# Gate rows loaded earlier and subtracted inside the product that spreads them, weights loaded ahead of the second input, call lists and PSUM banks in another order

## The edit

The two gate rows are loaded as two partitions instead of one row of 512 numbers, right behind the first quarter of the first weights. VectorE no longer subtracts them: GpSimd makes a tile with +1 in the first row and -1 in the second, and the product with it, now of two rows deep, spreads the difference. On TensorE this product stands before the first transposition instead of after the third first-layer product. The third quarter of the weights is issued ahead of the second X. 5 dummy matmuls instead of 10 stand behind the first transposition. ScalarE makes its warm call, which loads the table, and the widened identity later. Call lists of all four engines and the bank of nearly every product are in another order. The diff, with the middle of the long call lists left out:

```diff
@@ -91,20 +91,19 @@
 NBANK = 8
 
 PSUM_FILLS = [
-    [("T", 0), ("L1", 0, 1), ("L1", 0, 3), ("BC", 0), ("X", 0, 1), ("PX", 0, 0), ("HP", 0), ("G", 1, 0), ("G", 1, 1),
-     ("T", 4)],
-    [("L1", 0, 0), ("L1", 0, 2), ("L1", 1, 0), ("L2", 0, 1, 1), ("L1", 1, 2), ("DT", 0), ("L2", 1, 0, 1),
-     ("DEC", 0, 1, 0), ("DT", 1), ("PX", 0, 1), ("Y", 0, 1), ("SUM", 1)],
-    [("WG",), ("L2", 0, 0, 1), ("T", 2), ("X", 0, 0), ("X", 1, 1), ("PX", 1, 0), ("CPT", 1), ("Y", 1, 1),
-     ("O", 1, 1), ("L2", 2, 0, 0), ("L1", 3, 3)],
-    [("T", 1), ("L2", 0, 0, 0), ("L2", 1, 0, 0), ("SUM", 0), ("DEC", 0, 0, 1), ("G", 0, 1), ("CPT", 0), ("Y", 0, 0),
-     ("O", 0, 0), ("DEC", 1, 0, 0), ("L1", 2, 1), ("L1", 3, 0), ("L1", 3, 2), ("L2", 3, 1, 0)],
-    [("L1", 1, 1), ("L2", 1, 1, 0), ("G", 0, 0), ("DEC", 0, 1, 1), ("DEC", 1, 0, 1), ("PX", 1, 1), ("T", 5),
-     ("L1", 3, 1)],
-    [("L2", 0, 1, 0), ("L1", 1, 3), ("L2", 1, 1, 1), ("DEC", 0, 0, 0), ("T", 3), ("X", 1, 0), ("MS", 0, 1),
-     ("SB", 1), ("L1", 2, 0), ("HP", 1), ("L1", 2, 3), ("MS", 1, 0), ("MS", 1, 1), ("L2", 2, 1, 1), ("L2", 3, 0, 1)],
-    [("SB", 0), ("BC", 1), ("MS", 0, 0), ("O", 0, 1), ("DEC", 1, 1, 1), ("L1", 2, 2), ("O", 1, 0), ("L2", 2, 0, 1)],
-    [("DEC", 1, 1, 0), ("Y", 1, 0), ("L2", 2, 1, 0), ("L2", 3, 0, 0), ("L2", 3, 1, 1)],
+    [("WG",), ("L2", 0, 1, 0), ("BC", 0), ("L2", 1, 0, 1), ("SUM", 0), ("DEC", 0, 1, 1), ("G", 1, 0), ("O", 0, 0),
+     ("PX", 1, 1), ("O", 1, 0), ("L2", 2, 0, 0), ("L2", 3, 0, 1)],
+    [("T", 0), ("L1", 0, 1), ("T", 1), ("L1", 1, 1), ("L1", 1, 2), ("L2", 1, 1, 0), ("DEC", 0, 0, 0), ("BC", 1),
+     ("SB", 1), ("DEC", 1, 0, 0), ("L1", 3, 2)],
+    [("L1", 0, 0), ("L1", 0, 2), ("L2", 0, 0, 0), ("L2", 0, 1, 1), ("L1", 1, 3), ("L2", 1, 1, 1), ("DEC", 0, 0, 1),
+     ("T", 3), ("CPT", 0), ("PX", 0, 1), ("O", 0, 1), ("DEC", 1, 0, 1), ("L1", 2, 1), ("L1", 2, 0), ("L1", 3, 0),
+     ("L1", 3, 1), ("L2", 3, 0, 0)],
+    [("L1", 0, 3), ("L2", 0, 0, 1), ("T", 2), ("DT", 0), ("DEC", 0, 1, 0), ("DT", 1), ("HP", 0), ("Y", 0, 1),
+     ("MS", 0, 0), ("MS", 0, 1), ("SUM", 1), ("DEC", 1, 1, 1), ("L1", 2, 2), ("MS", 1, 0), ("T", 5), ("L1", 3, 3)],
+    [("L1", 1, 0), ("L2", 1, 0, 0), ("X", 0, 1), ("G", 1, 1), ("CPT", 1), ("Y", 1, 1), ("O", 1, 1), ("L2", 2, 1, 1)],
+    [("X", 0, 0), ("G", 0, 0), ("X", 1, 0), ("DEC", 1, 1, 0), ("L2", 3, 1, 0)],
+    [("SB", 0), ("PX", 1, 0), ("HP", 1), ("Y", 1, 0), ("L2", 2, 1, 0), ("L2", 3, 1, 1)],
+    [("G", 0, 1), ("PX", 0, 0), ("Y", 0, 0), ("X", 1, 1), ("T", 4), ("L1", 2, 3), ("MS", 1, 1), ("L2", 2, 0, 1)],
 ]
 
 
@@ -141,9 +140,9 @@
         ident, ident4 = cst[:, K_ID:K_ID + P], sb("ident4", 4 * P)[:, :]
         bo, bias_row = sb("bo", NEXP * D), sb("bias_row", NEXP * D, F32R)
         ones_rows = sb("ones_rows", P, F32R)
-        wg_row, wgr = sb("gprod", NEXP * D), sb("wgr", D)
-        gprod = [wg_row[:, t * D:(t + 1) * D] for t in range(TPS)]
-        ones, ones_row = sb("ones", 1), sb("ones_row", P)
+        wg_rows, wgr = sb("gprod", NEXP * D), sb("wgr", D)
+        gprod = [wg_rows[:, t * D:(t + 1) * D] for t in range(TPS)]
+        ones, sign_rows = sb("ones", 1), sb("sign_rows", P)
 
 
 
@@ -244,8 +243,8 @@
             "wo_in", "consts_in", "biases_in", "gate_in", "stored"))
         wa_split, wi_split = ([sem(f"{w}_{part}_done") for part in ("hi", "lo")] for w in ("wa", "wi"))
         wb_hi_done, wb_lo_done = sem("wb_hi_done"), [sem(f"wb_lo{e}_done") for e in range(NEXP)]
-        ones_set, ones_rows_set, ident_set, gate_row_set, ident4_set, wo_scaled = (sem(n) for n in (
-            "ones_set", "ones_rows_set", "ident_set", "gate_row_set", "ident4_set", "wo_scaled"))
+        ones_set, ones_rows_set, ident_set, signs_set, ident4_set, wo_scaled = (sem(n) for n in (
+            "ones_set", "ones_rows_set", "ident_set", "signs_set", "ident4_set", "wo_scaled"))
         bias_cleared, bias_hi_done, bias_set = (sem(n) for n in ("bias_cleared", "bias_hi_done", "bias_set"))
         ln = {e: sem(f"norm_{e}") for e in ("bn", "mv", "veps", "rstd", "shift0", "shift", "xn", "xn_act", "xhi")}
         ff = {e: sem(f"ffn_{e}") for e in ("dot", "masks", "hhi", "hlo", "hlo_pool")}
@@ -279,7 +278,8 @@
             g.affine_select(ident, ones_rows[:, :].bitcast(F32), [[-1, P]], ALU.is_equal, 0.0, base=0,
                             channel_multiplier=1).then_inc(ident_set, 1)
             g.memset(bo[:, :], 0.0).then_inc(bias_cleared, 1)
-            g.memset(ones_row[0:1, :], 1.0).then_inc(ones_set, 1)
+            g.affine_select(sign_rows[0:NEXP, :], ones_rows[0:NEXP, :].bitcast(F32), [[0, P]], ALU.is_equal, -1.0, base=0,
+                            channel_multiplier=1).then_inc(signs_set, 1)
             g.memset(cpt[:, :], 0.0).then_inc(ones_set, 1)
 
         def pe_warm(pe, n):
@@ -337,17 +337,12 @@
             w = st_wo.rearrange("p (q d) -> p q d", q=NQ)
             g.tensor_tensor(w, w, prm[:, Q_NW:Q_NW + NQ].unsqueeze(2).broadcast_to([P, NQ, D]), ALU.mult).then_inc(wo_scaled, 1)
 
-        def dve_gate_row(v):
-
-            v.wait_ge(s_wg, 16)
-            v.tensor_tensor(wg_row[0:1, 0:D], wg_row[0:1, 0:D], wg_row[0:1, D:2 * D], ALU.subtract).then_inc(gate_row_set, 1)
-
         def pe_gate_rows(pe):
 
             dst, done = fill(pe, "WG")
-            pe.wait_ge(ones_set, 4)
-            pe.wait_ge(gate_row_set, 1)
-            pe.matmul(dst[:, 0:D], ones_row[0:1, :], wg_row[0:1, 0:D], start=True, stop=True).then_inc(done, 1)
+            pe.wait_ge(signs_set, 1)
+            pe.wait_ge(s_wg, 16)
+            pe.matmul(dst[:, 0:D], sign_rows[0:NEXP, :], wg_rows[0:NEXP, 0:D], start=True, stop=True).then_inc(done, 1)
 
         def act_gate_rows(a):
             src, done = filled(a, "WG")
@@ -887,7 +882,7 @@
             if s:
                 filled(a, "Y", s - 1, 1)
             if s == 0:
-                a.wait_ge(ones_set, 5)
+                a.wait_ge(ones_set, 4)
             for q in range(NQ):
                 ins = a.activation(cpt[by_pair(q), q * P:(q + 1) * P], src[by_pair(q), 0:P], ACT.Copy)
             ins.then_inc(done, 1)
@@ -992,7 +987,7 @@
             sp.dma_start(stage_ab[:, first:Q_END + (p + 1) * n_wa // NPAIR], wa[p]).then_inc(s_wa[p], 16)
 
         def sp_gate(sp):
-            sp.dma_start(wg_row[0:1, :], wg).then_inc(s_wg, 16)
+            sp.dma_start(wg_rows[0:NEXP, 0:D], wg).then_inc(s_wg, 16)
 
         def sp_bias(sp):
             sp.wait_ge(bias_cleared, 1)
@@ -1024,11 +1019,11 @@
         def _(sp):
             sp_x(sp, 0)
             sp_wa(sp, 0)
+            sp_gate(sp)
             sp_wa(sp, 1)
+            sp_wa(sp, 2)
             sp_x(sp, 1)
-            sp_wa(sp, 2)
             sp_wa(sp, 3)
-            sp_gate(sp)
             sp_bias(sp)
             sp_wb(sp, 0)
             sp_wb(sp, 1)
@@ -1047,200 +1042,200 @@
         def _(pe):
             for n in range(0, 22):
                 pe_warm(pe, n)
+            pe_gate_rows(pe)
             pe_turn(pe, 0)
-            for n in range(22, 32):
+            for n in range(22, 27):
                 pe_warm(pe, n)
             pe_first(pe, 0, 0)
             pe_first(pe, 0, 1)
             pe_first(pe, 0, 2)
-            pe_gate_rows(pe)
             pe_turn(pe, 1)
             pe_first(pe, 0, 3)
+            pe_first(pe, 1, 0)
             pe_first(pe, 1, 1)
-            pe_first(pe, 1, 0)
+            pe_second(pe, 0, 1, 0)
             pe_second(pe, 0, 0, 0)
-            pe_second(pe, 0, 1, 0)
             pe_second(pe, 0, 1, 1)
             pe_second(pe, 0, 0, 1)
             pe_second(pe, 0, 0, 2)
             pe_second(pe, 0, 0, 3)
             pe_second(pe, 0, 1, 2)
             pe_second(pe, 0, 1, 3)
...
             pe_pair(pe, 0, 'X', 0)
+            pe_second(pe, 1, 0, 1)
+            pe_second(pe, 1, 1, 2)
             pe_second(pe, 1, 0, 2)
-            pe_second(pe, 1, 0, 1)
-            pe_pair(pe, 0, 'X', 1)
-            pe_second(pe, 1, 1, 2)
             pe_second(pe, 1, 0, 3)
             pe_second(pe, 1, 1, 3)
+            pe_pair(pe, 0, 'X', 1)
             pe_sums(pe, 0)
+            pe_decay(pe, 0, 0, 1)
             pe_decay(pe, 0, 1, 0)
             pe_decay(pe, 0, 0, 0)
-            pe_decay(pe, 0, 0, 1)
+            pe_decay(pe, 0, 1, 1)
             pe_pair(pe, 0, 'G', 0)
...
-            pe_first(pe, 3, 3)
+            pe_second(pe, 3, 0, 0)
             pe_second(pe, 3, 1, 0)
-            pe_second(pe, 3, 0, 0)
+            pe_second(pe, 3, 1, 1)
             pe_second(pe, 3, 0, 1)
-            pe_second(pe, 3, 1, 1)
             pe_second(pe, 3, 0, 2)
+            pe_second(pe, 3, 1, 2)
             pe_second(pe, 3, 0, 3)
-            pe_second(pe, 3, 1, 2)
             pe_second(pe, 3, 1, 3)
...
         def _(a):
-            act_warm(a)
-            act_ident4(a)
             act_wa_hi(a, 0)
             act_xt_hi(a, 0)
+            act_warm(a)
             act_wa_hi(a, 1)
             act_wa_hi(a, 2)
             act_hidden(a, 0, 0)
+            act_bias_hi(a)
```

(211 more changed lines are left out.)

60 lines of the change are left out of this document (20 added, 40 removed).

## The program it belongs to

```python
def _L0_ffn_ref(x, Wg, W0a, b0a, W0b, b0b, W1a, b1a, W1b, b1b):
    scores = jax.nn.softmax(jnp.einsum('bsh,eh->bse', x, Wg), axis=-1)
    top_expert = jnp.argmax(scores, axis=-1)
    h0 = jax.nn.gelu(jnp.einsum('bsh,fh->bsf', x, W0a) + b0a, approximate=False)
    out0 = jnp.einsum('bsf,hf->bsh', h0, W0b) + b0b
    h1 = jax.nn.relu(jnp.einsum('bsh,fh->bsf', x, W1a) + b1a)
    out1 = jnp.einsum('bsf,hf->bsh', h1, W1b) + b1b
    mask0 = (top_expert == 0).astype(x.dtype)[..., None]
    return out0 * mask0 + out1 * (1.0 - mask0)
...
    # _L0_attn_ref, on the normed x
    zxbcdt = jnp.einsum('bld,di->bli', hidden_states, W_in)
    # gate, xBC, dt; a causal convolution of 4 taps and silu on xBC; dt = softplus(dt + dt_bias)
    # h = h * exp(dt * A) + (dt * x) B ;  y = h C  + D_skip * x, over the sequence
    y = y * _silu(gate)
    y = y * jax.lax.rsqrt(jnp.mean(y * y, axis=-1, keepdims=True) + EPS) * norm_w
    return jnp.einsum('bld,do->blo', y, W_out)
...
x = x + 0.5 * _L0_ffn_ref(_layernorm(x), ...)
x = x + _L0_attn_ref(_layernorm(x), ...)
x = x + 0.5 * _L0_ffn_ref(_layernorm(x), ...)
```

## Baseline

| what | value |
| --- | --- |
| time, median of 3 runs | 101.7 us (101.59 to 106.55) |
| profiled execution, span of the slowest core | 100.1 us (cores 99.0 to 100.1) |
| TensorE matmul busy | 95.2 us, 95% |
| VectorE busy | 74.9 us, 75% |
| ScalarE busy | 64.7 us, 65% |
| GpSimd busy | 38.5 us, 39% |
| chain that ended last | PE 86%, DMA 8%, SPq 2% |
| granted TensorE clock | 0.997 to 1.000 on every core |

### Profiler output for the unedited kernel

The page is one execution under the profiler, slowest core; times in us unless marked ns, Lnnn a source line. Parts: engine busy times, 40 slices in busy tenths (PEclk is TensorE's granted clock), DMA queues, the critical chain, the costliest instruction groups (busy, mean ns, idle before and its releaser), DMA issues.

```text
span 100.1 us, 2183 instructions; the slowest of 8 cores (99.0 to 100.1 us)
## 1 busy us (share of the span) xinstructions
PE 95.2 (95%) x764; PEld 86.5 (86%) x764; DVE 74.9 (75%) x202; ACT 64.7 (65%) x128; POOL 38.5 (39%) x53
## 2 busy tenths in 40 slices
PE   5999799999999999999999999999999999999990
PEld 3769689999999999999796889898968999999980
DVE  0468499468693999999998999999966557167831
ACT  6142899969457948979859798799874002278300
POOL 7120200645519054899964352684042430000000
PEclk9999999999999999999999999999999999999999
DMA  1989999400000000000000000000000000001111
GB/s 45 198 249 307 297 287 278 168 0 0 3 0 7 3 0 0 0 0 7 0 0 0 0 10 0 0 0 3 7 0 0 0 0 0 7 0 52 52 42 63
DMA packets 2720, 5.21 MB, mean 52 GB/s; under 512 B 275, under 2 KB 1427, under 8 KB 2710
## 3 DMA queue, kind: packets, MB, share of 16 engines
q1 hardware_dynamic: 2710, 5.08, 17.5%
HBM read 4.56 MB, written 0.52 MB: 51 GB/s over the span
## 4 chain that ended last, share of the span: by engine, by line
PE 86%; DMA 8%; SPq 2%; issue 1%; ACT 1%; DVE 0%
PE bank L268 56%; DMA stage_ab<-in_wa 8%; PE bank L959 7%; PE bank L909 4%; PE bank L799 4%; PE bank L442 3%; PE bank L544 2%; PE bank L836 2%; PE bank L905 2%; PE bank L784 1%; SPq L992 1%; SPq L988 1%; PE bank L951 1%; ACT hidf L512 1%; PE bank L870 1%
## 5 line engine op out<-in xcount | busy, mean ns | idle before, releaser
L268 PE MATMUL bank<-wb_hi,hid_hi 128*128 128x256 f32 x64 | 18.1, 282 | 0.0
L268 PE MATMUL bank<-wb_lo,hid_hi 128*128 128x256 f32 x64 | 17.9, 280 | 0.0
L268 PE MATMUL bank<-wb_hi,hid_lo 128*128 128x256 f32 x64 | 17.9, 280 | 0.0
L512 ACT ACTIVATE hidf<-bank,stage_ab 128x256 f32<-128x256 f32 x32 | 13.2, 468 | 4.1 <-PE bank L268 2.8
L268 PE MATMUL bank<-xt_hi,wa_hi 128*128 128x256 f32 x64 | 13.3, 289 | 0.7 <-ACT hidf L512 0.7
L629 DVE SCALAR_TENSOR_TENSOR acc<-bank,stage_ab,acc 128x255 f32<-128x255 f32 (+5 forms) x30 | 13.8, 472 | 0.1
L268 PE MATMUL bank<-xt_lo,wa_hi 128*128 128x256 f32 x64 | 12.8, 281 | 0.0
L268 PE MATMUL bank<-xt_hi,wa_lo 128*128 128x256 f32 x64 | 12.7, 279 | 0.0
L525 DVE TENSOR_TENSOR hid_lo<-hidf,hid_hi 128x512 fp32r<-128x512 f32 x14 | 9.6, 686 | 3.5 <-ACT hid_hi L519 3.5
L268 PEld LDWEIGHTS bank<-wb_lo,hid_hi 128*128 128x128 f32 x64 | 12.1, 188 | 0.0
L268 PEld LDWEIGHTS bank<-wb_hi,hid_hi 128*128 128x128 f32 x64 | 12.0, 188 | 0.0
(11 more groups left out here) (131 smaller groups left out, 220.0 us busy)
## 6 DMA issues: line engine op xcount, KB each, us to landing
stage_ab<-in_wb SPq DMA_DIRECT2D x2, 512.0 KB, 7.9
stage_ab<-in_wa SPq DMA_DIRECT2D x3, 256.0 KB, 7.6
stage_io<-in_win SPq DMA_DIRECT2D x1, 640.0 KB, 9.9
X<-in_x SPq DMA_DIRECT2D x2, 256.0 KB, 4.5
stage_io<-in_win SPq DMA_DIRECT2D x2, 256.0 KB, 10.7
stage_io<-in_wout SPq DMA_DIRECT2D x1, 512.0 KB, 11.3
out<-X SPq DMA_DIRECT2D x4, 128.0 KB, 1.7
stage_ab<-in_wa SPq DMA_DIRECT2D x1, 284.5 KB, 4.1
```

What stands on the lines that cost most here:

```text
L268: ins = pe.matmul(dst, lhs(a, k), rhs(b, k), start=begin and n == 0, stop=end and n == len(passes) - 1)
L512: ins = a.activation(hidf[n % 2][:, m, :], src[:, m * SEQ:(m + 1) * SEQ], func, bias=prm[:, Q_B0 + 2 * p + m:Q_B0 + 2 * p + m + 1])
```

## Timing with the edit

The edit cost 9.0% of the run time.

The changed kernel takes 111.2 us (111.0 to 111.5), against 101.8 us: 1.090 times the kernel before, 95% interval 1.084 to 1.096. The slowest core's span is 109.4 us (100.1 before), and all eight cores lie between 107.3 and 109.4.

A forecast was written before the change was run, and what follows sets the result against it. TensorE was taken as the bound, busy 95.2 of 100.1 us. Terms at the start, -0.7 + 0.4 - 0.6 + 0.15 + 0.45 = -0.3 us, carried to the end gave 101.4 us, range 100.7 to 102.6.

The forecast's parts named there:

- TensorE bounds the kernel ... reordered calls can give back little more than these waits: Whole run: TensorE, busy 95.2 of 100.1 us, waited for other engines only 1.2, 0.7 and 0.2 us, limiting any gain.
- The middle has no wait of TensorE to win: Middle of the kernel: no gain there; small new waits from reordering only stretch the range further up than down.
- The strongest way to the other side: From 45 to 77 us, one late VectorE tap, scan or hidden split makes TensorE wait 1 to 2 us, twice: 103.9 us.
- -0.7 us for the third quarter: Start: third quarter of the first weights lands about 9.5 instead of 10.29 us, removing TensorE's wait before the third first-layer product.
- -0.3 us at the second transposition: Start: sum of all five terms, the second transposition coming 0.3 us earlier than 13.96 us; carried to the end.
- +0.4: Start: spreading (gate) product of 0.69 us now before the first transposition, which waited 0.2 us for VectorE anyway; costs about 0.4.
- -0.6: Start: the spreading (gate) product no longer stands behind the third first-layer product; gains 0.6 us.
- two terms of 0.15 and 0.45 us: Start: ScalarE's moved table load delays the second product, about +0.15; later second X and normalization delay the second transposition, +0.45.

## Afterwards

### Why the prediction was wrong

**The main cause.** The time rose from 101.8 to 111.2 us because the new call lists put VectorE operations that read two SBUF tensors, or normalize in SBUF, beside large GpSimd operations, and VectorE is held there until GpSimd's operation ends. Fifteen such operations took 11.2 us longer than the shortest of their form; before, hardly any did (0.2 us). With GpSimd's large operations cut to a few columns in both kernels, and no call moved, the changed kernel took 103.2 us and the kernel before 103.0: 0.15 us apart instead of 9.4 by the slowest core, and 1.0 instead of 8.8 by the median core. Between the second and fifth transpositions the cut took 8.7 us from the changed kernel and nothing from the other. About 1 us of the loss is therefore the new order's own, at the start for the most part.

**How it becomes time.** Between 19 and 34.5 us the route is a wait. Gate products placed ahead of a hidden split took 1.50, 1.52 and 0.95 us instead of 0.42, the split came late, and TensorE waited 1.4 and 0.3 us; the normalization took 2.67 us instead of 0.74, beside two projection splits, one of which had been moved behind the reciprocal root that the normalization also waits for, and TensorE waited another 1.1 and 0.8 us. Those 3.6 us are two thirds of the 5.5 that the stretch lost. Most of the rest is slower matmuls: after the first two waits TensorE's granted clock stood at its 1.2 GHz level instead of 2.4 GHz from 25.8 to 29.2 us (0.51 of full speed). The start-to-start step of a second-layer matmul, 0.12 us before the drop, was 0.21 us in it. A core of the same execution whose clock stayed at 1.00 lost 1.3 us less between the second and fifth transpositions. From 34.5 to 73 us VectorE is busy for 93% of the time in both kernels, so what it is held for there passes into the time: it was busy for 35.9 us instead of 32.2, and the stretch grew by 3.7.

**"TensorE bounds the kernel ... reordered calls can give back little more than these waits" (1.2, 0.7 and 0.2 us).** Nothing here speaks against it for the gain, and it is the ground of the wrong range. An engine with no waits tells what can't be won; it doesn't tell what can be lost. VectorE was at 90% and more from 32.5 to 72.6 us before in all slices but one (the prediction read 45 to 77 us), and a bound on the upper side had to come from it.

**"The middle has no wait of TensorE to win", with small new waits as the only price.** This is the step that failed. The prediction took each VectorE operation at its duration before and counted only its place in the queue. At 0.42 us each the four gate products would have been harmless: with GpSimd's operations cut they were done at 20.6 us and the hidden split behind them at 21.2, ahead of the product that needs it. What had to be checked for each moved call was which GpSimd operation would run at that time. The trace before gave both terms: 23 of GpSimd's busy microseconds lay in sixteen operations of 1.3 to 1.9 us each, and VectorE's eight gate products took 0.42 us on average. That the two hardly ever met was a property of the old order, and the prediction took it for one of the operations.

**"The strongest way to the other side", 103.9 us: a late VectorE operation makes TensorE wait 1 to 2 us, twice.** The right engine, VectorE, and the right victims, TensorE's waits for hidden splits; the size was less than a quarter of what came (2.2 against 9.4 us), since it knew no mechanism that slows many operations at once.

**"-0.7 us for the third quarter" of the first weights, loaded ahead of the second X.** Held: it landed at 8.97 us instead of 10.29, and the wait of 0.73 us before the third first-layer product is gone.

**"-0.3 us at the second transposition."** It came 0.47 us later on the slowest core (14.43 against 13.96 us) and 1.2 us later by the median core. "+0.4" for the gate product ahead of the first transposition was nothing: after it TensorE still waited 0.43 us for VectorE, and the first transposition came 0.6 us later because the first X had landed 0.6 us later on that core (4.08 against 3.50). "-0.6" for its place behind the third product was won and lost again: a wait of 0.57 us for the normalization stands there now. A table load of 1.28 us did stand between the first transposed split and the second weight split, as forecast, and ended at 9.5 us; but it had not moved there, as one stayed at 0.79 us, and the kernel has both. It was priced by TensorE, which waited only 0.2 and 0.2 us for weights. It cost more through VectorE: the weight splits could not start before 10.25, and the statistics of the second X stood behind two of them, at 11.46 us instead of 8.83, with the second transposition behind that. The second X itself had landed at 9.73. The two costs were written as two terms of 0.15 and 0.45 us and were one chain.

**What stays open.** Which of the held operations between 34.5 and 73 us costs how much was read from the trace, not tried one by one, and no order was built that keeps the new start and loses the overlap. That late results of GpSimd are not the cause is argued from the waits (2.1 us for GpSimd after, 5.4 before), as the cut removes them together with the holds. The 0.6 us that the new order still loses between the second and fifth transpositions with GpSimd cut was not traced further, and no run tried the start alone.

### What to carry to other kernels

Before moving a VectorE call that reads two SBUF tensors, or a `tensor_scalar` in SBUF, look at what GpSimd runs at its new time: beside a GpSimd operation of 1.3 us a product of 0.42 us took 1.5. Beside such operations put VectorE work that reads PSUM, or `batch_norm_stats`, which took no longer there. And when one engine shows no waits, take the upper end of the range from the next busiest engine and from its busy time if its operations meet others, not from the small waits of the first.

### What the runs showed of the hardware

- A VectorE `tensor_scalar` on SBUF that began at 6.43 us, behind the first of three back-to-back GpSimd memsets (6.33 to 10.13 us), took 3.85 us instead of 0.4: it was not let in between them. A GpSimd operation that only writes SBUF is enough, for this operation. The Trainium skill, "SBUF — State Buffer", section "Who interferes with whom", says that `tensor_scalar` can enter a 2-port mode and then contends with GpSimd; the trace agrees, with 3.85 us.
- A VectorE operation of 16 columns, with two SBUF inputs, is held as long as a large one: 1.83 us instead of 0.17 beside a GpSimd product of 1.88 us. The cost is the rest of GpSimd's operation, whatever VectorE's own size.
- GpSimd is held in its turn: a weight split took 1.50 us where a gate product had begun 0.06 us before it, and 1.30 us otherwise.
- `batch_norm_stats`, whose one input and output lie in SBUF, is not held: two took 0.74 us together, both inside a GpSimd split of 1.30 us, and 0.74 us with GpSimd idle. Nor is a VectorE operation that has one SBUF input and one in PSUM: the scan took 1.22 us beside GpSimd and 1.21 on average.
